# Three local reorderings in a fused recurrent-plus-attention kernel: early transpositions, ScalarE's order, and roots of late chains

### What does this kernel compute?

```python
x = x + rnn(x, h0=cond)                       # h = tanh(h @ Wh + x @ Wx + b), 128 steps
xn = layer_norm(logmap0(x))                   # logmap0: arctanh(|x|) * x / |x|
xm = expmap0(xn * (1 + sc_msa) + sh_msa)      # sh, sc, g: parts of cond @ w_ada + b_ada
q, k, v = (_to_heads(plin(xm, w, b)) for w, b in qkv)    # plin = expmap0(logmap0(x) @ w + b)
attn = softmax(logmap0(q) @ logmap0(k).T / sqrt(8))
attn_out = plin(_from_heads(expmap0(attn @ logmap0(v))), w_o, b_o)
x1 = mobius_add(x, expmap0(g_msa * logmap0(attn_out)))
xm = expmap0(layer_norm(logmap0(x1)) * (1 + sc_mlp) + sh_mlp)
ff = plin(plin(xm, w_f1, b_f1), w_f2, b_f2)
out = x + mobius_add(x1, expmap0(g_mlp * logmap0(ff)))
```

### Which lines change?

Three things are changed. In the projection, the roots of the late clip chains (pairs 1 to 3) and of the last layer-norm chain are taken by ScalarE's Sqrt in place of VectorE's steps of `rsqrt`; `weave` is replaced by explicit interleavings, and the centring and squares of units 6 and 7 on ScalarE, and their modulation on GpSimd, stand one unit earlier. Behind attention, units 0 and 1 are transposed straight after the last weighted values, their output products go to banks 1 and 2, and the last normalisation on VectorE stands behind the first gate. In the second norm, ScalarE's `sums(5)` stands ahead of `root_var(1)` and `copy_uT3(0)` ahead of `residual(3)`, and VectorE's `new_x(3)` stands behind `quadratic(0)`.

```diff
+        def product_bank(v):
+            return 1 + v if v < 2 else 6 + v % 2
...
@@ GpSimd
-            project(2, 0, 2)
             for u in range(2):
                 modulate(GROUPS - 2 + u, u, u0_last, u + 1)
-            for j in range(3, GROUPS - 2):
+            for j in range(2, GROUPS - 2):
                 project(j, j % 2, j // 2 + 1)
...
@@ ScalarE
+            def root_late(squared, rooted, count, to, at):
+                act.wait_ge(squared, count)
+                A.activation(S[:, to, 0:PAIRW], S[:, at, 0:PAIRW], ACT.Sqrt).then_inc(rooted, 1)
...
                     A.activation(SQT[:, :, k, :], Tq[par][:, :, k, :], ACT.Square).then_inc(sqt_done, 1)
+                    if k == 2 and j in (0, 2, 4):
+                        root_late(late_us_sq, late_us_root, j // 2 + 1, 17, 16)
...
                 roots(j)
+                if j == 0:
+                    root_late(late_xn_sq, late_xn_root, 1, 1, 0)
+                if j == 1:
+                    root_late(late_var_sq, late_var_root, 1, 6, 14)
...
                 project(j, j % 2)
-                if j == 2:
+                if j == 1:
                     for u in range(2):
                         centred_u(GROUPS - 2 + u, u)
-                if j == 3:
+                if j == 2:
                     for u in range(2):
                         square_u(GROUPS - 2 + u, u, U1, u_stored, uss_done, squ_done)
...
+            sums(5)
             root_var(1)
-            sums(5)
...
             root_clip(0)
+            copy_uT3(0)
             residual(3)
             for v in range(2, 4):
                 centred(v)
-            copy_uT3(0)
...
@@ VectorE
-            late = both(late_clip, norm_pair(GROUPS // 2 - 1))
-            weave(late, project(0, 0), 2)
-            weave(late, project(1, 1), 3)
-            chain = both(clip_pair(GROUPS // 2 - 2), late)
-            weave(chain, project(2, 0), 3)
-            run(chain)
-            run(project(3, 1))
-            chain = clip_pair(GROUPS // 2 - 1)
-            weave(chain, project(4, 0), 2)
-            run(chain)
-            for j in range(5, GROUPS):
-                run(project(j, j % 2))
+            def clip_late(i):
+                dve.wait_ge(uss_done, 2 * i + 2)
+                at = slice(PAIRW * i, PAIRW * (i + 1))
+                V.tensor_scalar(S[:, 16, 0:PAIRW], USS[:, at], EPS2, None, ALU.max).then_inc(late_us_sq, 1)
+                yield
+                dve.wait_ge(late_us_root, i)
+                run(clip1.link(V.tensor_scalar(S[:, 18, 0:PAIRW], S[:, 17, 0:PAIRW], 1.0 / CLIP, 1.0, ALU.mult, ALU.max)))
+                V.reciprocal(RU[:, at], S[:, 18, 0:PAIRW]).then_inc(ru_ready, 1)
+
+            def norm_late(i):
...
+                V.tensor_scalar(row(0), row(7), float(D), EPS2, ALU.mult, ALU.max).then_inc(late_xn_sq, 1)
+                yield from log_norm(V, row, SI[:, 0, 0:PAIRW], SI[:, 1, 0:PAIRW], ln1, lambda: dve.wait_ge(late_xn_root, 1))
...
+                V.tensor_scalar(row(14), row(7), LN_EPS, None, ALU.add).then_inc(late_var_sq, 1)
+                yield True
+                dve.wait_ge(late_var_root, 1)
+                yield from link(V.reciprocal(row(15), row(6)))
...
+            def with_clip(j, par, pair):
+                steps, clip = project(j, par), clip_late(pair)
+                some(steps, 1)
+                if j:
+                    for u in range(2):
+                        sum_u(2 * pair + u, u, squ_done, uss_done)
+                some(steps, 1)
+                some(clip, 1)
+                some(steps, 2)
+                run(clip)
+                return steps
+
+            norm = norm_late(GROUPS // 2 - 1)
+            steps = with_clip(0, 0, 1)
+            until(norm)
+            some(steps, 3)
+            for _ in range(3):
+                some(norm, 2)
+                some(steps, 1)
+            run(steps)
+            steps = project(1, 1)
+            for _ in range(5):
+                some(steps, 1)
+                some(norm, 3)
+            until(norm)
+            some(steps, 3)
+            run(norm)
+            run(steps)
+            for j in range(2, GROUPS):
+                run(with_clip(j, j % 2, j // 2 + 1) if j in (2, 4) else project(j, j % 2))
...
             normal(N - 2, 0)
-            normal(N - 1, 1)
...
             gate(0)
+            normal(N - 1, 1)
...
             new_x(2)
-            new_x(3)
             dve.wait_ge(up_ones, 2)
             quadratic(0)
             clip_v(0)
+            new_x(3)
...
@@ TensorE (o_products writes product_bank(j) in place of bank 6 + par)
+            back(N - 3, 1)
+            for hf in range(2):
+                weighted(N - 1, 1, hf)
+            for j in range(2):
+                o_transposes(j, j)
+            back(N - 2, 0)
+            o_products(0, 0)
+            back(N - 1, 1)
+            o_products(1, 1)
+            o_transposes(2, 0)
             pe.wait_ge(o_norm, N)
-            o_transposes(0, 0)
-            for j in range(GROUPS):
+            for j in range(2, GROUPS):
```

More of the change, by code:

```diff
@@ L346, in build @@
         us_sq, us_root = sem("us_sq"), sem("us_root")
+        late_us_sq, late_us_root = sem("late_us_sq"), sem("late_us_root")
+        late_xn_sq, late_xn_root = sem("late_xn_sq"), sem("late_xn_root")
+        late_var_sq, late_var_root = sem("late_var_sq"), sem("late_var_root")
         chain_clip3 = sem("chain_clip3")
@@ L912, in sums @@
                     at = slice(t * D, (t + 1) * D)
-                    ins = A.activation(SQ3[par][:, 0, at], ps[:, 6 + par, at], ACT.Square, accum_out=R3[:, 0, TILES * v + t:TILES * v + t + 1])
+                    ins = A.activation(SQ3[par][:, 0, at], ps[:, product_bank(v), at], ACT.Square, accum_out=R3[:, 0, TILES * v + t:TILES * v + t + 1])
                 ins.then_inc(sqp_ready, 1)
@@ L1205, in _ @@
                 pair(i)
-            late_clip = clip_pair(GROUPS // 2 - 3)
-            some(late_clip, 2)
+            for u in range(2):
+                sum_u(2 + u, u, squ_done, uss_done)
             states(GROUPS - 1, 1, GROUPS // 2)
@@ new lines, in norm_late, with row @@
+            def norm_late(i):
+                link, add = ln1.link, ln1.add
+                at = slice(PAIRW * i, PAIRW * (i + 1))
+                mean, var = MV[:, at, 0], MV[:, at, 1]
+                def row(k):
+                    return S[:, k, 0:PAIRW]
+                yield from link(V.tensor_tensor(row(6), mean, mean, ALU.mult))
+                yield from link(V.tensor_tensor(row(7), row(6), var, ALU.add))
+                add(V.tensor_scalar(XN[0][:, at], row(7), float(D), None, ALU.mult))
+                V.tensor_scalar(row(0), row(7), float(D), EPS2, ALU.mult, ALU.max).then_inc(late_xn_sq, 1)
+                yield from log_norm(V, row, SI[:, 0, 0:PAIRW], SI[:, 1, 0:PAIRW], ln1, lambda: dve.wait_ge(late_xn_root, 1))
+                yield from link(V.tensor_tensor(row(6), row(12), row(12), ALU.mult))
+                yield from link(V.tensor_tensor(row(7), row(6), var, ALU.mult))
+                V.tensor_scalar(row(14), row(7), LN_EPS, None, ALU.add).then_inc(late_var_sq, 1)
+                yield True
+                dve.wait_ge(late_var_root, 1)
+                yield from link(V.reciprocal(row(15), row(6)))
+                yield from link(V.tensor_tensor(LA[:, at], row(12), row(15), ALU.mult))
+                V.scalar_tensor_tensor(LB[:, at], LA[:, at], -1.0, mean, ALU.mult, ALU.mult).then_inc(ln_ready, 1)
@@ L1401, in gate @@
                 dve.wait_ge(wo_ps, v + 1)
-                V.tensor_tensor(by_tile(cols(GA, v, GW)), by_tile(ps[:, 6 + v % 2, :]), ada_unit(2, v), ALU.mult).then_inc(ga_ready, 1)
+                V.tensor_tensor(by_tile(cols(GA, v, GW)), by_tile(ps[:, product_bank(v), :]), ada_unit(2, v), ALU.mult).then_inc(ga_ready, 1)
             def update_products(v):
@@ L1881, in _ @@
                         weighted(n - 1, 1 - n % 2, hf)
[L1882 to L1886, removed]
             def o_transposes(j, par):
@@ L1901, in o_products @@
                 for k in range(TILES):
-                    mm(ps[:, 6 + par, k * D:(k + 1) * D], first_row[:, :], bo[:, :], start=True, stop=False)
-                    ins = mm(ps[:, 6 + par, k * D:(k + 1) * D], oT[par][:, k * P:(k + 1) * P], wo_sb[:, :], start=False, stop=True)
+                    bank = product_bank(j)
+                    mm(ps[:, bank, k * D:(k + 1) * D], first_row[:, :], bo[:, :], start=True, stop=False)
+                    ins = mm(ps[:, bank, k * D:(k + 1) * D], oT[par][:, k * P:(k + 1) * P], wo_sb[:, :], start=False, stop=True)
                 ins.then_inc(wo_ps, 1)
-            pe.wait_ge(pv_ps, N)
+            back(N - 3, 1)
[8 more added lines that the diff above has]
+            o_transposes(2, 0)
             pe.wait_ge(o_norm, N)
-            o_transposes(0, 0)
-            for j in range(GROUPS):
+            for j in range(2, GROUPS):
                 if j < GROUPS - 1:
```

### What does the profiler show before the change?

The page is one execution under the profiler, slowest core; times in us unless marked ns, Lnnn a source line. Parts: engine busy times, 40 slices in busy tenths (PEclk is TensorE's granted clock), DMA queues, the critical chain, the costliest instruction groups (busy, mean ns, idle before and its releaser), DMA issues.

```text
span 453.5 us, 11214 instructions
## 1 busy us (share of the span) xinstructions
PE 315.8 (70%) x4225; PEld 220.3 (49%) x4225; DVE 308.8 (68%) x1006; ACT 263.9 (58%) x648; POOL 127.9 (28%) x124
## 2 busy tenths in 40 slices
PE   5799899785445476737999997853268579899300
PEld 4454455453233244535777766753145356577300
DVE  0037589889996997762656653798657866566874
ACT  1223233233347648777999983986557367646834
POOL 2000727365345746660000000000101246462400
PEclk9788666659568758865999999975588689899855
DMA  4538410000111011110222341200000000000033
GB/s 117 152 84 186 99 46 1 3 2 0 27 26 27 1 27 27 26 49 24 72 66 77 104 127 52 83 1 0 0 1 2 0 0 1 1 2 0 0 94 93
DMA packets 34978, 19.28 MB, mean 43 GB/s; under 512 B 3473, under 2 KB 34098, under 8 KB 34930
## 3 DMA queue, kind: packets, MB, share of 16 engines
q1 hardware_dynamic: 34592, 18.49, 15.9%
q10 hardware_dynamic: 338, 0.15, 0.1%
HBM read 11.98 MB, written 6.65 MB: 41 GB/s over the span
## 4 chain that ended last, share of the span: by engine, by line
DVE 29%; PE 27%; ACT 14%; issue 11%; DMA 8%; SPq 5%; POOL 4%; DVEq 0%; ACTq 0%; POOLq 0%
PE ps L1861 6%; DMA Vb<-v_scratch 5%; PE ps L1921 3%; PE ps L1800 3%; PE ps L1672 3%; DMA x_st<-in_x_dram 2%; PE ps L1871 2%; ACT QK L965 2%; ACT X L950 2%; DVE Tq L1232 2%; PE ps L1848 2%; DVE X L1429 1%; PE ps L1792 1%; ACT SQT L822 1%; SPq L522 1%
## 5 line engine op out<-in xcount | busy, mean ns | idle before, releaser
L779 ACT ACTIVATE hsT<-ps 128x32 f32<-128x32 f32 x128 | 25.2, 197 | 68.2 <-PE ps L1672 68.2
L893 ACT ACTIVATE Pb<-ps 128x1024 f32<-128x1024 f32 x64 | 61.9, 1022 | 4.4 <-PE ps L1848 3.9
L749 POOL TENSOR_TENSOR UP<-QK,RU 128x512 f32<-128x512 f32 x8 | 8.3, 1040 | 143.0 <-DVE RU L1459 141.9
L1672 PE MATMUL ps<-hsT,wh_sb 128*32 128x32 f32 x1016 | 40.2, 232 | 5.5 <-ACT hsT L779 2.5
L1800 PE MATMUL ps<-wqkv_sb,uT 128*128 128x384 f32 x64 | 34.6, 706 | 10.6 <-ACT uT L808 7.0
L1672 PEld LDWEIGHTS ps<-hsT,wh_sb 128*32 128x32 f32 x1016 | 24.4, 127 | 35.8 <-ACT hsT L779 34.0
L1861 PE MATMUL ps<-Pb,Vb 128*32 128x128 f32 x1024 | 35.9, 283 | 3.0 <-DMA Vb<-v_scratch 2.1
L1297 DVE COPY x_st<-ps 128x512 f32<-128x512 f32 x32 | 22.1, 692 | 23.1 <-PE ps L1861 23.1
L1921 PE MATMUL ps<-uT,w_sb 128*128 128x512 f32 x64 | 37.0, 713 | 0.0
L813 ACT ACTIVATE QK<-ps 128x1024 f16<-128x1024 f16 x28 | 27.6, 1016 | 15.5 <-PE ps L1792 15.5
L1932 PEld LDWEIGHTS ps<-w_sb,Pb 128*128 128x128 f32 x256 | 31.4, 192 | 8.2 <-issue 6.7
(11 more groups left out here) (260 smaller groups left out, 829.0 us busy)
## 6 DMA issues: line engine op xcount, KB each, us to landing
v_scratch<-Vaug SPq DMA_DIRECT2D x16, 144.0 KB, 2.5
Vb<-v_scratch SPq DMA_DIRECT2D x32, 72.0 KB, 2.0
x_st<-in_x_dram SPq DMA_DIRECT2D x32, 64.0 KB, 2.3
X<-in_x_dram SPq DMA_DIRECT2D x16, 128.0 KB, 3.8
o_scratch<-ob SPq DMA_DIRECT2D x32, 64.0 KB, 2.0
out_dram<-X SPq DMA_DIRECT2D x16, 128.0 KB, 2.5
ada<-ada_scratch SPq DMA_DIRECT2D x4, 384.0 KB, 5.7
U<-o_scratch SPq DMA_DIRECT2D x8, 128.0 KB, 2.9
```

Source lines behind the costliest of these rows:

```text
L779: A.activation(hsT[par][:, s * N:(s + 1) * N], ps[:, par, s * N:(s + 1) * N], ACT.Tanh).then_inc(h_ready, 1)
L893: A.activation(Pb[par][:, 2 * hf:2 * hf + 2, :, :].rearrange("p g j q -> p (g j q)"), ps[:, bank:bank + 2, :].rearrange("p g c -> p (g c)" ...
L1672: ins = mm(ps[c:c + 32, par, s * N:(s + 1) * N], wh_sb[:, c:c + 32], rhs, start=False, stop=s == STEPS - 1, skip_group_check=True)
```

### How long did it take before?

| what | value |
|---|---|
| median of 3 runs | 451.97 us (451.91 to 452.27) |
| profiled execution, its own time | 455.25 us |
| profiled execution, span | 453.5 us |
| PE busy | 315.8 us (70%) |
| VectorE (DVE) busy | 308.8 us (68%) |
| ScalarE (ACT) busy | 263.9 us (58%) |
| GpSimd (POOL) busy | 127.9 us (28%) |
| chain that ended last | DVE 29%, PE 27%, ACT 14%, issue 11%, DMA 8% |

### What happened to the run time?

The kernel now needs 2.7% less time.

The changed kernel took 441.94 us (median of 4, 439.62 to 443.10) where the kernel before took 451.94 us (median of 4): 10.0 us less by the medians. The ratio is 0.973, with a 95% interval from 0.968 to 0.978. The two profiled executions differ by more, 455.25 against 441.13 us of their own time: that of the kernel before was 3.3 us longer than its median, that of the changed kernel 0.8 us shorter.

What follows compares the result with a forecast made beforehand. The prediction took the late chains of the projection to run on VectorE with ScalarE behind them, and later stages to wait between engines. Its terms, 3 + 2.6 + 0.6 + 2.4 = 8.6 us off, gave 443.4 us, range 438.5 to 449.5.

Steps and rivals of the forecast that it cites:

- The projection: Projection, late chains: root steps off VectorE and units 6 and 7 centred one unit earlier take 3 us off, most uncertain term.
- The first gate: Between attention and output projection: transposing two units right behind the weighted values starts the gate near 280.6, 2.6 us earlier.
- The sums in the variance root's wait: Second norm, ScalarE: unit 5's sums fill its 3.87 us idle ahead of the variance root, worth about 0.6 us.
- The earlier copy: Second norm: copying before the third residual starts feed-forward products some 4 us earlier; about 2.4 us should survive.
- The way to the slower side: Projection: in-order ScalarE stalls at moved centring and new roots, first units slip 2 us or more; about 455 us; slower 0.08.

### Why was the prediction right, and which term was mis-sized?

The main cause is the projection of the eight units (the eighths of the tokens): with its part alone the kernel took 448.87 us against 455.19, 6.3 us less, nearly half of what the whole change gave when timed the same way (441.76 against 456.09, 14.3 us). The part behind attention alone gave 2.5 us and the order of the second norm alone 2.9. The forecast of 443.4 us, range 438.5 to 449.5, held: 441.94 us was measured. The kernel before explains why 10.0 us were first measured and 14.3 later: it took 451.94 us in the first timing and 456.09 in the last, while the changed kernel took 441.94 and 441.76.

That the forecast came within 1.5 us is therefore in part luck. It took 8.6 us off a start of 451.97 us; timed again, the kernel before took 456.09 us, 4.1 us more than that start, and the change gave 5.7 us more than forecast, so the two errors nearly cancel. What makes the kernel before faster in some timings stays open. The traces show one place where executions differ before anything that was changed: the last step of the recurrence starts at 97.15 to 99.93 us in the eight of them.

- **The projection was to give 3 us. It gave 6.3; this term was mis-sized.** The prediction saw both causes, root steps on VectorE and the 4.42 us wait of unit 3 behind ScalarE's centring of units 6 and 7. It put the steps at about 5 us, though its own four roots of nine steps of 0.17 us make 6.1, and counted only 3 us in all, because the centring remains and ScalarE might wait for the norm chain instead. The second reason didn't come true: in the traces ScalarE shows no wait ahead of any of the five late roots or of the centring. VectorE waits instead, 1.47, 2.02 and 0.23 us in units 0, 2 and 4. The first is mostly ScalarE's load of its tables (1.28 us), which now stands ahead of the first late root. The second is the centring that remains: with the centring left at its old place this wait was 0.23 us. Unit 3's wait fell from 4.42 to 0.59 us.
- **Either cause taken away alone gave less than half.** With the roots moved but the centring left in place the kernel gained 2.2 us, and VectorE then waited 5.73 us at unit 3. With the centring moved but the roots on VectorE it gained 2.5 us; unit 3's wait was 0.59 us, but VectorE came to it later. Leaving out either one thus costs some 4 of the 6.3 us. These intervals are wide; the traces agree. From the recurrence's last statistics to the last evacuation it is 175.60 to 176.63 us without the projection part, 173.88 and 173.45 with one of the two, and 168.30 to 169.80 with both. Up to unit 7's head sums alone this doesn't show: counted from unit 0's, it is 87.01 us before, 82.61 and 82.47 with one of them, and 79.87 with both. The new interleaving is in all three; what it gives by itself was not tried.
- **GpSimd's modulations were moved, not shortened.** While they ran, VectorE's copy of 1024 halves took 1.47 us, in unit 3 before (150.28 us) and in unit 2 after (136.19 us); without them it took 0.43 us. So this loss stayed and only changed its unit. The Trainium skill, GPSIMD Engine Reference, section Specifications, says that GpSimd shares its memory interfaces with VectorE and contends with two-port modes and two-input instructions there. The trace agrees for VectorE's product of two inputs (128x192), 1.31 us beside the modulations and 0.36 us without them; whether the copy runs in a two-port mode no trace shows.
- **The first gate was to come 2.6 us earlier.** From the last evacuation to the gate it took 3.31 us, against 6.08 to 6.38 us in the kernels without this part: 2.8 to 3.1 us. With this part alone the kernel took 452.74 us, 2.5 us less (interval 1.5 to 4.6). The last normalisation behind the gate cost nothing that shows, apart from 0.3 us before the variance root.
- **The sums in the variance root's wait were to give 0.6 us.** They gave 0.67, read from the variance root's start to the centring's: VectorE's coefficients became the limit, as forecast (ScalarE waits 1.41 us for them).
- **The earlier copy was to start some 4 us earlier and keep 2.4 us.** It started 3.9 us earlier relative to the centring. At the second copy 0.4 to 1.6 us went back, which leaves 2.3 to 3.5 us, and for the reason forecast: ScalarE waits 1.96 us ahead of unit 3's centring, because VectorE makes that unit's new row behind the quadratic sums. With the new order of the second norm alone the kernel took 452.29 us, 2.9 us less for both terms together (interval 0.2 to 3.6), against 3.0 forecast.
- **The way to the slower side didn't occur.** ScalarE was to stall at the roots and the centring until each of the first units slipped by 2 us. It shows no wait ahead of any of them, its Sqrt of a late chain took 0.2 us, and there is no further load of its tables: in the projection both kernels show one load of 1.28 us, at 107.60 us before and at 104.44 us after. The Trainium skill, ScalarE: Activation LUTs, section Table sets, advises to batch functions of one set; the projection's other functions evidently run beside Sqrt without another load here.

### What carries over to other kernels?

When two engines hand a row of units to each other, look for the limit unit by unit: here VectorE's root steps held back some units and ScalarE's centring another, and relieving one alone gave 2.2 or 2.5 us, both together 6.3. A function that another engine has in one instruction is worth moving off a chain of small dependent steps, if its result is asked for a little ahead of the need. In an engine that runs in order, search for waits of some microseconds that have ready work standing behind them; three such swaps here gave 5.4 us by their medians (2.5 and 2.9) without removing any work.

### What did the runs show of the hardware that was not expected?

The same instructions of the same feed-forward step took 4.33 us in one execution and 5.62 us in another (8 matmuls of 512 columns): first the kernel before, then the kernel with only the part behind attention changed, whose instructions are the same here.

```profile
329.28 4.33 PE L1921 MATMUL ps<-uT,w_sb 128*128 128x512 f32 x8
...
327.38 5.62 PE L1927 MATMUL ps<-uT,w_sb 128*128 128x512 f32 x8
```

The windows below give the stretch and its length, busy times of PE, PEld (TensorE's weight loads), DVE, ACT and POOL with their instructions, then the granted clock of TensorE, the share of the DMA engines and GB/s, for the same two kernels.

```profile
323.00:327.00 4.00, 0.00 (x0) 0.00 (x0) 1.64 (x7) 3.32 (x9) 0.00 (x0) 0.50 0.00 0
327.40:329.30 1.90, 1.90 (x9) 1.90 (x10) 0.00 (x0) 0.00 (x0) 0.00 (x0) 0.50 0.00 0
329.30:331.50 2.20, 2.20 (x5) 1.03 (x5) 1.79 (x11) 0.43 (x1) 0.00 (x0) 0.67 0.00 0
331.50:333.60 2.10, 2.10 (x7) 0.86 (x6) 1.77 (x3) 1.63 (x3) 0.00 (x0) 1.00 0.00 0
```

```profile
321.00:325.00 4.00, 0.00 (x0) 0.00 (x0) 1.74 (x7) 3.21 (x9) 0.00 (x0) 0.50 0.00 0
325.50:327.40 1.90, 1.90 (x9) 1.90 (x10) 0.00 (x0) 0.00 (x0) 0.00 (x0) 0.50 0.00 0
327.40:329.60 2.20, 2.20 (x4) 0.99 (x4) 1.79 (x11) 0.27 (x1) 0.00 (x0) 0.50 0.00 0
329.60:331.70 2.10, 2.10 (x4) 0.83 (x3) 1.78 (x3) 1.08 (x2) 0.00 (x0) 0.56 0.00 0
331.70:333.20 1.50, 1.50 (x8) 0.73 (x6) 0.00 (x0) 0.88 (x3) 0.00 (x0) 1.00 0.00 0
```

In both, TensorE had been idle for 4 us at a granted clock of 0.50 (1.2 GHz) and began its work at that level. One execution was at 0.67 on average in the next 2.2 us, the other still at 0.50, and at 0.56 in the 2.1 us after that, before both reached 1.00 (2.4 GHz). The second copy behind it came 1.28 us later (12.04 against 10.76 us behind the first). Why the clock rose later in one of them the traces don't show. So a stage of small pieces can differ by over a microsecond between two executions of the same instructions, as much as some of the terms judged here. With the copy moved ahead, the second copy stood at 12.40 us in all three traces, though there the same 8 matmuls took 4.08 to 5.32 us: ScalarE's own work sets it then.
